# Regrouping the chunk steps of a scan kernel, and moving one product of a recurrence to GpSimd

## The chip, the cores and the metric

The kernel runs on the 8 cores of one Trainium2 chip. Each core works on 8 of the 64 images and exchanges nothing with the others. The metric is the time in microseconds of the slowest core. A core has a matrix engine (TensorE, PE in the profile; PEld is its weight load), VectorE (DVE), ScalarE (ACT), GpSimd (POOL) and SyncE (SP), each with a queue of its own that it works off in order, held together by semaphores.

## The reference

Input `x` is (64, 64, 32, 32): images, channels, rows, columns. Three layers follow each other, each with a normalisation ahead of it and a residual sum behind it.

1. A diagonal recurrence. The image is skewed so that step `n` works on one of 63 anti-diagonals:

```python
gates = W0 @ shift(h) + W1 @ h + b + itos(x[:, n])     # i, g, f, o
c_new = sigmoid(f) * c + sigmoid(i) * tanh(g)
h_new = c * sigmoid(o)                                 # the old c
```

2. A state-space scan (Mamba-like) over 1024 tokens, forwards and backwards: a projection, a short convolution, step sizes `dt`, and a scan in chunks. Within a chunk the output is `(decay * (C B^T)) @ x`; across chunks a state is carried: `y += (C * decay) @ state`, `state = state * decay + B^T x`. Then a skip, a gate `silu(z)`, a root-mean-square norm and an output projection.

3. A mixture of 8 experts of which each token uses two.

## The kernel before

**Recurrence.** 63 diagonals (`DIAGS`), one step each, all images of a core side by side: 128 partitions (two halves of 64 channels) by `N` columns, with `N` = 128 in the first 32 steps and then 4 less in each. TensorE adds four terms into PSUM for each of the gates o, i, f and g: a bias, the input, and two taps of `h`, each as 64x64 tiles (`tiles`, L424). In every step it first waits for `c` (`c_ready`), adds bias and input of all four gates, waits for `h`, and adds the taps, o and i first, then f and g. ScalarE takes o as soon as it is there (L785), then f and i in one instruction over two PSUM banks (L788), then tanh of g, which shares a bank with i (L789). VectorE does the rest, five instructions: `h` (L1056), `f*c` (L1059), `i*g` in two halves (L1064), and the sum `c` (L1067). GpSimd adds `h` to the image as the residual (L1336). From step 36 on VectorE does one small instruction of the weights' set-up behind each step.

The waits of an instruction are written ahead of it. For `h` they are written in this order:

```python
dve.wait_ge(gate_done, 3 * n + 1)
dve.wait_ge(gate_mm, 4 * n + 1)
if n:
    dve.wait_ge(c_ready, n)
```

**Four passes over pairs of images.** Layers 2 and 3 run over pairs of images, four times. A pass has a front (`front`), which is laid out over steps `j` by the hand-written table `SCHED`, and chunk steps (`chunks`). In the front, 40 fills go through four PSUM banks (`FB`): 4 `bc`, 8 `x`, 8 `z`, 8 `e`, 4 `bt`, 8 `xt`; TensorE fills a bank (L506, L511, L513, L516, L520), ScalarE or VectorE reads it (L836 for `z`). Between them run the steps of layer 3 of the pair before (the second norm L1075 to L1100, `turn_experts` L457, the routing, the experts). `own_rows` (L851) makes `U`, the rows of the decays, four times over, once for each stream.

**Chunk steps.** A stream is an image with a direction, so a pass has four (`NST`, index `q`; `e` is the direction); each has 8 chunks (`NCH`, index `k`) of 128 tokens. For each `k`: `decays` (L672 with contraction over 128 rows, most of them zero for a given stream, then the mask in two column tiles, L674), exponential on ScalarE (L962), `scores` (L685) into bank 4, their product on VectorE (L1290), `outputs` (within the chunk L697, and with the carried state L702), `states` (L712), skip and state update on VectorE (L1298, L1305, L1307), the gate on GpSimd (L1400). TensorE's order for a chunk is: decays of `k+1`, outputs of direction 0, states 0, outputs of direction 1, scores 0 of `k+1`, states 1, scores 1 of `k+1`. VectorE's order is the four products of `k`, then skip and states of `k`. Behind the quarters of a chunk the first norm and the turns of the next pair are placed (`begin`, `BEHIND`); the last pass has no next pair.

Of the kernel before, what the change touches and what calls it, by code (L numbers as in the profile page):

```python
# [7 lines left out]
BF16 = mybir.dt.bfloat16  # L8
# [4 lines left out]
P = 128  # L13
# [103 lines left out]
def build(nc, d, out):  # L117
    with ExitStack() as ctx:
# [13 lines left out]
        cols, acol, ones_di = sb("cols", [P, C_END]), sb("acol", [P, 1]), sb("ones_di", [P, C])  # L132
        biasrow, ones_bf = sb("biasrow", [P, 2 * NE], BF16), sb("ones_bf", [P, Q], BF16)
# [33 lines left out]
        GG, IG = [carve(COLS) for _ in range(2)], carve(COLS)  # L167
# [21 lines left out]
        U = carve(NST * T // 2).bitcast(BF16).rearrange("p (q t) -> p q t", q=NST)  # L189
# [42 lines left out]
        h_ready, c_part, c_ready, resid_done = sem("h_ready"), sem("c_part"), sem("c_ready"), sem("resid_done")  # L232
        spilled, pads_done = sem("spilled"), sem("pads_done")
        cleared, gb_step = sem("cleared"), sem("gb_step")
# [21 lines left out]
        u_done = signal("u_done", NST)  # L256
# [9 lines left out]
        y_mm, st_mm, st_done = signal("y_mm", NST * NCH), signal("st_mm", 2 * NCH), signal("st_done", NST * NCH)  # L266
# [27 lines left out]
        SETUP = 16  # L294
# [32 lines left out]
        GATE_AT = {GATE_O: (0, 1, 0, 0), GATE_F: (2, 2, 0, 0), GATE_I: (3, 2, 0, 1), GATE_G: (3, 2, COLS, 1)}  # L327
# [78 lines left out]
        def _(pe):  # L406
# [21 lines left out]
            for n in range(DIAGS):  # L428
# [21 lines left out]
            pe.wait_ge(gate_done, 3 * DIAGS)  # L450
# [42 lines left out]
            def fill(t, j):  # L493
                what, b, u, e = fills[j]
                if j >= FB:
                    await_(pe, read_by[j - FB][0], t, read_by[j - FB][1])
# [15 lines left out]
                elif what == "z":  # L512
                    ins = mm(o, wz[:, e, :], xs[:, c0 + e:c0 + e + HALF], start=True, stop=True)  # L513
                elif what == "e":
                    await_(pe, u_done, t, 2 * e + b + 1)
                    ins = mm(o, sele[:, 2 * e + b, :], U[:, 2 * e + b, us], start=True, stop=True)  # L516
# [148 lines left out]
            def decays(t, k):  # L665
# [4 lines left out]
                for q in range(NST):  # L670
                    c = chunk(q, k)
                    mm(ps[:, q, :], U[:, q, Q * c:Q * c + Q], V[:, c, :, :], start=True, stop=False, skip_group_check=True)  # L672
# [16 lines left out]
            def outputs(t, k, e):  # L689

                c, bank = chunk(2 * e, k), 6 + e
                for q in (2 * e, 2 * e + 1):
                    ys = slice(Q * (q % 2), Q * (q % 2) + Q)
                    await_(pe, m_done, t, NST * k + q + 1)
                    for h in range(HEADS):
                        hs = slice(32 * h, 32 * h + 32)
                        ins = mm(ps[hs, bank, ys], XDT[:, q, c, hs], LMS[k % 2][:, q, h, :], start=True, stop=k == 0,  # L697
                                 skip_group_check=True, tile_position=(0, 32 * h))
                    if k:
                        for h in range(HEADS):  # L700
                            hs = slice(32 * h, 32 * h + 32)
                            ins = mm(ps[hs, bank, ys], ST[hs, q, :], ED[hs, q, Q * c:Q * c + Q], start=False,  # L702
                                     stop=True, skip_group_check=True, tile_position=(32 * h, 32 * h))
# [823 lines left out]
```

## Time and profile before

| | us |
|---|---|
| median of 3 runs (717.88 to 719.28) | 718.0 |
| time of the profiled execution | 719.08 |
| its span on the slowest core (core 4) | 717.0 |
| TensorE busy | 602.4 |
| VectorE busy | 457.5 |
| ScalarE busy | 335.9 |
| GpSimd busy | 189.6 |

The profile is of one execution, on its slowest core; the eight cores lie between 711.0 and 717.0 us. Busy time is summed over a span whose parts differ, so the rows further below are read part by part. Matmuls overlap in TensorE's pipeline: the distance from the start of one group to the start of the next says what a group costs, not its busy time.

### The profile page before, as it was taken

To read this page: it belongs to the slowest core of one execution; us is meant where nothing else is said; L and a number is where in the kernel's file an instruction comes from. 1 tells how busy PE (TensorE), PEld (TensorE's weight loads), DVE (VectorE), ACT (ScalarE), POOL (GpSimd) and SP (SyncE) were. 2 spreads that over 40 slices of the span, in tenths; PEclk is the share of its full clock that TensorE was granted. 3 is DMA by queue.
4 is the path that set the end of the run, shared out by engine and by line. 5 is a ranking of instruction groups with operands and counts; after the bars stand their busy time and mean duration, and the time that the engine had idled before them with its cause. 6 is when DMAs were issued, how large, how long until landed. Compare 5 with 4: busy or idle time off the path is not lost.

```text
span 716.9 us, 19755 instructions; the slowest of 8 cores (711.0 to 717.0 us)
## 1 busy us (share of the span) xinstructions
PE 602.4 (84%) x8516; PEld 329.9 (46%) x8516; DVE 457.5 (64%) x1019; ACT 335.9 (47%) x647; POOL 189.6 (26%) x255
## 2 busy tenths in 40 slices
PE   0089997738979999899999998999999899998257
PEld 0077776622455543464545344455534454553142
DVE  0758888535457665767676485776757587663544
ACT  0244444245753559660445877243578633334100
POOL 0101232100543430612533033243311523441100
PEclk9999999757999999979999998999999889999659
DMA  8100001110401000520110052010004111000021
GB/s 231 65 3 5 4 5 49 37 42 16 102 1 31 3 2 1 117 59 1 30 32 2 2 117 59 2 31 2 2 2 100 39 39 30 3 3 2 0 59 30
DMA packets 10023, 24.39 MB, mean 34 GB/s; under 512 B 2360, under 2 KB 5584, under 8 KB 8912
## 3 DMA queue, kind: packets, MB, share of 16 engines
q1 hardware_dynamic: 8400, 21.57, 12.4%
q10 hardware_dynamic: 1536, 1.55, 0.8%
q8 instruction: 67, 1.10, 0.7%
q14 instruction: 20, 0.16, 0.1%
HBM read 6.87 MB, written 3.67 MB: 15 GB/s over the span
## 4 chain that ended last, share of the span: by engine, by line
PE 63%; DVE 19%; ACT 9%; issue 5%; ACTq 2%; DMA 1%; DVEq 0%; POOLq 0%; POOL 0%
PE ps L511 6%; PE ps L697 6%; PE ps L702 5%; PE ps L672 5%; PE ps L685 5%; PE ps L424 5%; PE ps L612 4%; PE ps L513 4%; PE ps L674 4%; PE ps L531 4%; DVE sb_work L1064 3%; PE ps L596 3%; PE ps L506 3%; PE ps L712 2%; PE ps L457 2%
## 5 line engine op out<-in xcount | busy, mean ns | idle before, releaser
L962 ACT ACTIVATE sb_work<-ps 128x512 f32<-128x512 f32 x128 | 71.6, 596 | 85.2 <-PE ps L674 85.1
L424 PE MATMUL ps<-sb_work 64*64 64x4 f32 (+31 forms) x3024 | 87.3, 256 | 4.4 <-issue 4.4
L1290 DVE TENSOR_TENSOR sb_work<-sb_work,ps 128x512 f32<-128x512 f32 x128 | 79.9, 680 | 3.8 <-PE ps L685 3.8
L1400 POOL TENSOR_TENSOR sb_work<-sb_work 128x256 f32<-128x256 f32 x64 | 46.5, 726 | 130.7 <-DVE sb_work L1298 130.7
L424 PEld LDWEIGHTS ps<-sb_work 64*64 64x64 f32 x3024 | 75.2, 147 | 7.1 <-issue 4.8
L1298 DVE SCALAR_TENSOR_TENSOR sb_work<-sb_work,sb_cols,ps 128x256 f32<-128x256 f32 x64 | 30.7, 480 | 65.3 <-PE ps L712 65.3
L1349 POOL TENSOR_TENSOR sb_work<-sb_work,sb_hdelta 128x512 bf16<-128x512 f32 x32 | 37.3, 1200 | 112.0 <-DVE sb_work L1136 112.0
L1384 POOL TENSOR_TENSOR sb_work<-sb_work 128x256 f32<-128x256 f32 x64 | 45.4, 732 | 46.3 <-DVE sb_work L1169 46.3
L511 PE MATMUL ps<-sb_work,sb_wc 128*128 128x512 f32 x128 | 57.3, 597 | 0.0
L697 PE MATMUL ps<-sb_work 128*32 128x128 f32 x1024 | 52.6, 284 | 3.1 <-DVE sb_work L1290 3.1
L1239 DVE TENSOR_TENSOR sb_work<-sb_work,ps 128x512 f32<-128x512 f32 x64 | 41.1, 683 | 21.7 <-PE ps L596 21.7
L672 PE MATMUL ps<-sb_work 128*128 128x512 bf16 x128 | 49.8, 389 | 0.2
L1336 POOL TENSOR_TENSOR sb_work<-sb_work 128x4 f32<-128x4 f32 (+31 forms) x63 | 22.6, 358 | 101.9 <-DVE sb_work L1056 101.9
L702 PE MATMUL ps<-sb_work 32*32 32x128 f32 x896 | 47.8, 283 | 0.0
L685 PE MATMUL ps<-sb_work 32*128 32x128 f32 x256 | 45.2, 296 | 2.5 <-DVE sb_work L1169 2.5
L457 PE MATMUL ps<-sb_ident,sb_work 128*128 128x128 f32 x128 | 24.5, 339 | 22.6 <-DVE sb_work L1100 18.8
L836 ACT ACTIVATE sb_work<-ps,sb_cols 128x512 f32<-128x512 f32 x48 | 31.2, 683 | 16.8 <-PE ps L511 14.6
L513 PE MATMUL ps<-sb_work,sb_wz 128*128 128x512 f32 x64 | 34.2, 686 | 5.7 <-ACT sb_work L836 5.7
L685 PEld LDWEIGHTS ps<-sb_work 32*128 32x128 f32 x256 | 33.0, 185 | 12.6 <-issue 5.6
L674 PE MATMUL ps<-sb_mask,sb_ident_bf 128*64 128x256 bf16 x256 | 38.4, 297 | 0.0
L511 PEld LDWEIGHTS ps<-sb_work,sb_wc 128*128 128x128 f32 x128 | 23.4, 189 | 31.6 <-issue 30.9
L898 ACT ACTIVATE sb_work<-ps 128x512 f32<-128x512 f32 x8 | 4.8, 597 | 69.3 <-PE ps L612 69.3
(171 smaller groups left out, 1065.6 us busy)
## 6 DMA issues: line engine op xcount, KB each, us to landing
sb_work<-sb_work SPq DMA_DIRECT2D x48, 256.0 KB, 4.7
out<-sb_work SPq DMA_DIRECT2D x8, 256.0 KB, 3.2
sb_work<-t_scratch SPq DMA_DIRECT2D x3, 512.0 KB, 4.1
sb_work<-in_x SPq DMA_DIRECT2D x4, 256.0 KB, 7.7
sb_work<-in_x ACTq DMA_DIRECT2D x4, 256.0 KB, 6.5
t_scratch<-sb_work SPq DMA_DIRECT2D x1, 768.0 KB, 5.0
sb_reset<-in_reset SPq DMA_DIRECT2D x1, 512.0 KB, 7.7
sb_work<-in_share_of SPq DMA_DIRECT2D x1, 512.0 KB, 7.9
```

The source lines that it names most:

```text
L424: ins = mm(to, w, rhs[rows], start=start, stop=stop, skip_group_check=True, tile_position=(C * h, C * (h ^ GATE_AT[g][3])))
L511: ins = mm(o, wc[:, e, jj, 0:DI], xs[:, a:a + HALF], start=jj == 0, stop=jj == 1)
L513: ins = mm(o, wz[:, e, :], xs[:, c0 + e:c0 + e + HALF], start=True, stop=True)
L672: mm(ps[:, q, :], U[:, q, Q * c:Q * c + Q], V[:, c, :, :], start=True, stop=False, skip_group_check=True)
L674: ins = mm(ps[m:m + MB, q, :].rearrange("p (h t) -> p h t", h=HEADS)[:, :, m:m + MB], ident_bf[:, m:m + MB], mask[:, q // 2, :, :], start= ...
L685: ins = mm(ps[:, 4, Q * q:Q * q + Q], BCS[p0:p0 + 32, b, Q * c:Q * c + Q], C4[p0:p0 + 32, q, Q * c:Q * c + Q], start=True, stop=True, tile ...
L697: ins = mm(ps[hs, bank, ys], XDT[:, q, c, hs], LMS[k % 2][:, q, h, :], start=True, stop=k == 0, skip_group_check=True, tile_position=(0, 3 ...
L702: ins = mm(ps[hs, bank, ys], ST[hs, q, :], ED[hs, q, Q * c:Q * c + Q], start=False, stop=True, skip_group_check=True, tile_position=(32 * ...
L962: do(LMS[k % 2][:, q, :, :], ps[:, q, :].rearrange("p (h t) -> p h t", h=HEADS), ACT.Exp, bias=0.0).then_inc(exp_done.sem, 1)
L1290: tt(LM[:, q, :, :], LM[:, q, :, :], ps[:, 4, Q * q:Q * q + Q].unsqueeze(1).to_broadcast([P, HEADS, Q]), ALU.mult).then_inc(m_done.sem, 1)
L1384: tt(hv(XDEC[:, k % 2, 2 * e:2 * e + 2, :]), hv(XDT[:, 2 * e:2 * e + 2, c, :]), ZT[:, c, 2 * e:2 * e + 2, HEADS:2 * HEADS].unsqueeze(3).to ...
L1400: tt(SZ[:, qs, cs], SZ[:, qs, cs], XC[:, qs, cs], ALU.mult).then_inc(yg_done.sem, 1)
```

## The change

- Recurrence: each gate has a PSUM bank to itself, four for even and four for odd steps. ScalarE takes o, i, f, g in four instructions. Its sigmoid of f goes to a tile `SF` in SBUF, GpSimd multiplies it by `c` into `FC`, and VectorE keeps `h`, the two halves of `i*g` (now into PSUM) and the sum. TensorE waits in two places: for o and i on `ig_done`, for f and g on `c_ready`. The waits of `h` are written with `c_ready` first.
- Chunk steps: within-chunk outputs of all four streams stand together, then all states, then all outputs with the carried state; scores run two chunks ahead and decays three; VectorE does the products of `k+1` ahead of skip and states of `k`.
- `decays` contracts over a stream's own 32 rows, so the four streams are four row tiles; `U` is made once. A set-up instruction (`ucol`) is added for it.
- The `z` fills contract over 64 rows, so the fills of the two directions are two row tiles and are issued as a pair.

```diff
-        GATE_AT = {GATE_O: (0, 1, 0, 0), GATE_F: (2, 2, 0, 0), GATE_I: (3, 2, 0, 1), GATE_G: (3, 2, COLS, 1)}
+        GATE_AT = {GATE_O: (0, 4, 0, 0), GATE_F: (1, 4, 0, 0), GATE_I: (2, 4, 0, 1), GATE_G: (3, 4, 0, 1)}
...
-                if n >= 2:
-                    pe.wait_ge(c_ready, n - 1)
                 for two in GATE_ORDER:
+                    if n >= 2:
+                        pe.wait_ge(*((ig_done, 2 * (n - 1)) if two == GATE_ORDER[0] else (c_ready, n - 1)))
                     for g in two:
-                        tiles(n, None, g, ones_bf[:, 0:N], N, g != GATE_G, False)
-                for two in GATE_ORDER:
+                        tiles(n, None, g, ones_bf[:, 0:N], N, True, False)
...
-                if j >= FB:
-                    await_(pe, read_by[j - FB][0], t, read_by[j - FB][1])
+                if j >= FB and (what != "z" or e == 0):
+                    ahead = j - FB + (what == "z")
+                    await_(pe, read_by[ahead][0], t, read_by[ahead][1])
...
-                    ins = mm(o, wz[:, e, :], xs[:, c0 + e:c0 + e + HALF], start=True, stop=True)
+                    rows = slice(C * e, C * e + C)
+                    ins = mm(o, wz[rows, e, :], xs[rows, c0 + e:c0 + e + HALF], start=True, stop=True,
+                             skip_group_check=True, tile_position=(rows.start, 0))
...
-                    mm(ps[:, q, :], U[:, q, Q * c:Q * c + Q], V[:, c, :, :], start=True, stop=False, skip_group_check=True)
+                    c, rows = chunk(q, k), stream(q)
+                    mm(ps[:, q, :], U[rows, Q * c:Q * c + Q], V[rows, c, :, :], start=True, stop=False, skip_group_check=True,
+                       tile_position=(rows.start, 0))
+                for q in range(NST):
                     for m in range(0, Q, MB):
...
                 if e:
                     await_(pe, g_half, t, k + 1)
+                elif k:
+                    await_(pe, m_done, t, NST * k)
...
-                scores(t, 0, 0)
                 decays(t, 0)
-                scores(t, 0, 1)
+                for e in range(2):
+                    scores(t, 0, e)
+                decays(t, 1)
+                for e in range(2):
+                    scores(t, 1, e)
+                decays(t, 2)
                 for k in range(NCH):
...
+                    for q in range(NST):
+                        within(t, k, q)
+                    await_(pe, xdec_done, t, 2 * k + 2)
+                    for e in range(2):
+                        states(k, e)
+                    begin(behind, 4 * k)
+                    if k:
...
+                        for q in range(NST):
+                            carried(k, q)
                     begin(behind, 4 * k + 1)
+                    if k + 2 < NCH:
+                        for e in range(2):
+                            scores(t, k + 2, e)
                     begin(behind, 4 * k + 2)
+                    if k + 3 < NCH:
+                        decays(t, k + 3)
                     begin(behind, 4 * k + 3)
...
-                act.wait_ge(gate_mm, 4 * n + 4)
-                fi = ps[:, 2 + 2 * par:4 + 2 * par, 0:N]
-                do(fi, fi, ACT.Sigmoid, bias=0.0).then_inc(gate_done, 1)
-                do(GG[par][:, 0:N], ps[:, 3 + 2 * par, COLS:COLS + N], ACT.Tanh, bias=0.0).then_inc(gate_done, 1)
+                act.wait_ge(gate_mm, 4 * n + 2)
+                do(ps[:, 4 * par + 2, 0:N], ps[:, 4 * par + 2, 0:N], ACT.Sigmoid, bias=0.0).then_inc(gate_done, 1)
+                act.wait_ge(gate_mm, 4 * n + 3)
+                do(SF[par][:, 0:N], ps[:, 4 * par + 1, 0:N], ACT.Sigmoid, bias=0.0).then_inc(gate_done, 1)
+                act.wait_ge(gate_mm, 4 * n + 4)
+                do(GG[par][:, 0:N], ps[:, 4 * par + 3, 0:N], ACT.Tanh, bias=0.0).then_inc(gate_done, 1)
...
-                for q in range(NST):
-                    do(U[:, q, :], REM, ACT.Identity, scale=col(C_UA + q), bias=col(C_UB + q)).then_inc(u_done.sem, 1)
+                do(U, REM, ACT.Identity, scale=ucol[:, 0:1], bias=ucol[:, 1:2]).then_inc(u_done.sem, 1)
...
-                dve.wait_ge(gate_done, 3 * n + 1)
-                dve.wait_ge(gate_mm, 4 * n + 1)
                 if n:
                     dve.wait_ge(c_ready, n)
+                dve.wait_ge(gate_done, 4 * n + 1)
+                dve.wait_ge(gate_mm, 4 * n + 1)
...
-                    dve.wait_ge(gate_done, 3 * n + 2)
-                    tt(sf, sf, c, ALU.mult).then_inc(c_part, 1)
-                    dve.wait_ge(gate_done, 3 * n + 3)
+                    dve.wait_ge(gate_done, 4 * n + 4)
...
-                    dve.wait_ge(c_part, 3 * n + 3)
+                    dve.wait_ge(ig_done, 2 * n + 2)
+                    dve.wait_ge(fc_done, n + 1)
                     dve.wait_ge(h_ready, n)
-                    tt(c_new, sf, IG[:, 0:N], ALU.add).then_inc(c_ready, 1)
+                    tt(c_new, ig, FC[:, 0:N], ALU.add).then_inc(c_ready, 1)
...
+                for q in range(NST):
+                    times_scores(0, q)
                 for k in range(NCH):
                     for q in range(NST):
+                        if k + 1 < NCH:
+                            times_scores(k + 1, q)
...
-                        await_(dve, st_mm, t, 2 * k + e + 1)
+                        if k:
+                            await_(dve, y_mm, t, 2 * (k - 1) + e + 1)
...
+                if n < DIAGS - 1:
+                    s0, s1 = span(n)
+                    if n:
+                        pool.wait_ge(c_ready, n)
+                    pool.wait_ge(gate_done, 4 * n + 3)
+                    tt(FC[:, 0:G4 * (s1 - s0)], SF[n % 2][:, 0:G4 * (s1 - s0)], Cs[n % 2][:, G4 * s0:G4 * s1], ALU.mult).then_inc(fc_done, 1)
```

The new functions `within`, `carried` and `states` are the loops of the old `outputs` and `states`, split at the carried state; the exponential of chunk `k` on ScalarE now waits for `within` of `k-2` (`ya_mm`), and what is placed behind a chunk's quarters on ScalarE stands one chunk later in its queue.

## Rows read from the trace of the kernel before

**Rows 1.** Windows: length, busy of PE, PEld, DVE, ACT, POOL (instructions); granted clock; DMA.

```profile
38.36:146.00 107.64, 92.68 (x3528) 78.54 (x3528) 81.84 (x332) 44.52 (x187) 22.32 (x62) 0.95 0.06 17
...
342.10:397.40 55.30, 54.54 (x916) 28.98 (x920) 39.08 (x87) 26.92 (x48) 23.00 (x32) 1.00 0.08 21
...
601.60:656.60 55.00, 53.29 (x896) 27.40 (x896) 34.18 (x82) 21.09 (x36) 23.03 (x33) 0.97 0.05 12
...
432.00:435.00 3.00, 2.57 (x4) 1.23 (x5) 1.05 (x1) 2.52 (x5) 2.32 (x3) 0.68 0.00 0
```

**Rows 2.** Timeline, PE: one chunk step; start, duration, engine, line.

```profile
370.00 0.42 PE L697 MATMUL ps<-sb_work 128*32 128x128 f32 x8
...
370.36 0.42 PE L702 MATMUL ps<-sb_work 32*32 32x128 f32 x8
...
370.71 0.71 PE L685 MATMUL ps<-sb_work 32*128 32x128 f32 x4
...
371.35 0.33 PE L712 MATMUL ps<-sb_work 128*32 128x32 f32 x16
...
372.25 0.39 PE L672 MATMUL ps<-sb_work 128*128 128x512 bf16 x1
...
372.57 0.30 PE L674 MATMUL ps<-sb_mask,sb_ident_bf 128*64 128x256 bf16 x2
...
372.80 0.39 PE L672 MATMUL ps<-sb_work 128*128 128x512 bf16 x1
```

**Rows 3.** Timeline, PE: the first chunk, which has no carried state.

```profile
347.89 0.65 PE L697 MATMUL ps<-sb_work 128*32 128x128 f32 x16
...
348.36 0.31 PE L712 MATMUL ps<-sb_work 128*32 128x32 f32 x16
```

**Rows 4.** Timeline: a full diagonal of the recurrence, from one h to its c.

```profile
65.86 0.29 DVE L1056 TENSOR_TENSOR sb_work<-sb_work,ps 128x128 f32<-128x128 f32 x1 [0.20 <-DVE sb_work L1067]
...
66.91 0.26 ACT L785 ACTIVATE ps<-ps 128x128 f32<-128x128 f32 x1 [0.69 <-PE ps L424]
...
67.41 0.37 ACT L788 ACTIVATE ps<-ps 128x256 f32<-128x256 f32 x1 [0.23 <-PE ps L424]
...
67.69 0.27 ACT L789 ACTIVATE sb_work<-ps 128x128 f32<-128x128 f32 x1
...
68.14 0.61 DVE L1064 TENSOR_TENSOR sb_work<-ps,sb_work 64x128 f32<-64x128 f32 x2
...
68.78 0.29 DVE L1067 TENSOR_TENSOR sb_work<-ps,sb_work 128x128 f32<-128x128 f32 x1
```

**Rows 5.** Timeline, DVE: skip and state update of a direction, then four products.

```profile
365.05 0.48 DVE L1298 SCALAR_TENSOR_TENSOR sb_work<-sb_work,sb_cols,ps 128x256 f32<-128x256 f32 x1 [1.20 <-PE ps L712]
...
365.77 2.47 DVE L1290 TENSOR_TENSOR sb_work<-sb_work,ps 128x512 f32<-128x512 f32 x4
```

**Rows 6.** Page, costliest groups: busy us, mean ns of one, idle before.

```profile
L962 ACT ACTIVATE sb_work<-ps 128x512 f32<-128x512 f32 x128 | 71.6, 596 | 85.2 <-PE ps L674 85.1
```

**Rows 7.** Timeline of a front: z fills, the norm behind them, turning to experts.

```profile
430.74 1.06 ACT L794 ACTIVATE sb_work<-sb_work 128x1024 f32<-128x1024 f32 x1 [2.14 <-DVE sb_work L1081]
...
432.43 7.12 PE L513 MATMUL ps<-sb_work,sb_wz 128*128 128x512 f32 x12 [1.90 <-ACT sb_work L836]
...
436.45 1.22 DVE L1100 SCALAR_TENSOR_TENSOR sb_work<-sb_work 128x1024 f32<-128x1024 f32 x1 [3.40 <-POOL sb_work L1357]
...
439.60 0.60 PE L457 MATMUL ps<-sb_ident,sb_work 128*128 128x128 f32 x4
```

**Rows 8.** Groups by line and shape, 86 to 98 us: busy us, mean ns of one.

```profile
L1336 POOL TENSOR_TENSOR sb_work<-sb_work 128x128 f32<-128x128 f32 x1 | 0.5, 528 | 1.2 <-DVE sb_work L1056 1.2
```

**Rows 9.** ScalarE by line and shape, 180 to 200 us.

```profile
L851 ACT ACTIVATE sb_work<-sb_work,sb_cols 128x1024 bf16<-128x1024 f32 x4 | 4.6, 1231 | 0.0
L836 ACT ACTIVATE sb_work<-ps 128x512 f32<-128x512 f32 x8 | 4.6, 598 | 1.3 <-PE ps L513 1.3
```

**Rows 10.** Chain that ended last, first front: start, us, what.

```profile
190.43 7.02 PE ps L513 x16
```

More of the change, by code:

```diff
@@ L166, in build @@
         Cs = [carve(COLS) for _ in range(2)]
-        GG, IG = [carve(COLS) for _ in range(2)], carve(COLS)
+        GG, SF = ([carve(COLS) for _ in range(2)] for _ in range(2))
+        FC = carve(COLS)
         BVS = carve(2 * NGATE * C + PARTS)
@@ L687, in scores, with within, carried, states @@
                 ins.then_inc((g_mm if e else g_half).sem, 1)
[L689 to L703, printed above, removed]
+            def within(t, k, q):
+                c, bank, ys = chunk(q, k), 6 + q // 2, slice(Q * (q % 2), Q * (q % 2) + Q)
+                await_(pe, m_done, t, NST * k + q + 1)
+                for h in range(HEADS):
+                    hs = slice(32 * h, 32 * h + 32)
+                    ins = mm(ps[hs, bank, ys], XDT[:, q, c, hs], LMS[k % 2][:, q, h, :], start=q % 2 == 0, stop=k == 0,
+                             skip_group_check=True, tile_position=(0, 32 * h))
+                ins.then_inc(ya_mm.sem, 1)
+            def carried(k, q):
+                c, bank, ys = chunk(q, k), 6 + q // 2, slice(Q * (q % 2), Q * (q % 2) + Q)
+                for h in range(HEADS):
+                    hs = slice(32 * h, 32 * h + 32)
+                    ins = mm(ps[hs, bank, ys], ST[hs, q, :], ED[hs, q, Q * c:Q * c + Q], start=False,
+                             stop=True, skip_group_check=True, tile_position=(32 * h, 32 * h))
+                if q % 2:
                     ins.then_inc(y_mm.sem, 1)
-            def states(t, k, e):
+            def states(k, e):
                 c, bank = chunk(2 * e, k), 6 + e
@@ L734, in chunks @@
                         await_(pe, st_done, t, NST * k)
+                    elif before is not None:
+                        await_(pe, outs_done, before, 2)
+                    for q in range(NST):
[5 more added lines that the diff above has]
+                    if k:
                         if k == 1:
@@ L737, in chunks @@
                                 await_(pe, way, t, 2)
-                    elif before is not None:
-                        await_(pe, outs_done, before, 2)
-                    await_(pe, xdec_done, t, 2 * k + 2)
-                    outputs(t, k, 0)
-                    begin(behind, 4 * k)
-                    states(t, k, 0)
+                        for q in range(NST):
+                            carried(k, q)
                     begin(behind, 4 * k + 1)
-                    outputs(t, k, 1)
-                    if k + 1 < NCH:
-                        scores(t, k + 1, 0)
+                    if k + 2 < NCH:
+                        for e in range(2):
+                            scores(t, k + 2, e)
                     begin(behind, 4 * k + 2)
-                    states(t, k, 1)
-                    if k + 1 < NCH:
-                        scores(t, k + 1, 1)
+                    if k + 3 < NCH:
+                        decays(t, k + 3)
                     begin(behind, 4 * k + 3)
@@ L954, in chunks @@
             def chunks(t, before, behind):
-                for k in range(NCH):
+                for k in range(NCH + 1):
                     for q in range(NST):
-                        await_(act, seg_mm, t, NST * k + q + 1)
-                        if k >= 2:
-                            await_(act, y_mm, t, NST * (k - 2) + q + 1)
-                        elif k == 0 and before is not None:
-                            await_(act, scaled, before, NUNIT)
-                        do(LMS[k % 2][:, q, :, :], ps[:, q, :].rearrange("p (h t) -> p h t", h=HEADS), ACT.Exp, bias=0.0).then_inc(exp_done.sem, 1)
-                        for f in SQUARES.get(4 * k + q, ()):
+                        if k < NCH:
+                            await_(act, seg_mm, t, NST * k + q + 1)
+                            if k >= 2:
+                                await_(act, ya_mm, t, NST * (k - 2) + q + 1)
+                            elif k == 0 and before is not None:
+                                await_(act, scaled, before, NUNIT)
+                            do(LMS[k % 2][:, q, :, :], ps[:, q, :].rearrange("p (h t) -> p h t", h=HEADS), ACT.Exp, bias=0.0).then_inc(exp_done.sem, 1)
+                        quarter = 4 * (k - 1) + q
+                        for f in SQUARES.get(quarter, ()):
                             f(t)
                         if behind is not None:
-                            for f in BEHIND.get(4 * k + q, ()):
+                            for f in BEHIND.get(quarter, ()):
                                 f(behind, t)
```

49 lines of the change are left out of this document (27 added, 22 removed).

## The prediction

> **What bounds the kernel now.** I read the windows by stage first. The recurrence takes 107.6 us, each of the three chunk stages with a next pair 55.3 us (one of them is shown), the last one 55.0 us, so 220.9 us in all [rows 1]. In a chunk stage TensorE is busy 54.5 of 55.3 us at the full clock (1.00, 2.4 GHz), VectorE 39.1, ScalarE 26.9, GpSimd 23.0: there TensorE's own queue sets the time. In the recurrence no engine is full, so I read it as a chain of waits.
>
> The timeline of a chunk step shows what TensorE spends; distances from start to start count. Decays of a stream: 0.32 us from L672 to the mask, 0.23 to the next L672, so 0.55 and for four streams 2.20. Outputs: 0.36 within the chunk (L697), 0.35 carried (L702), for four streams 2.84. Scores 0.64 per direction (L685). States 0.26 per direction (L712) [rows 2]. A chunk with carried state sums to 2.20 + 2.84 + 1.28 + 0.52 = 6.8 us; eight of them, with a shorter first one, the start and the turns, make up the 55.
>
> Two streams of L697 with nothing between them take 0.47 us, 0.235 each [rows 3], against 0.36 where L702 follows each. Four column tiles of 128 columns do run at once, and 0.12 us is paid at each change of tile shape. Of 6.8 us about 2 is such changes: eight in decays, eight in outputs, one at scores.
>
> For the recurrence I read one full diagonal from `h` to the `c` that it makes. `h` ends at 66.15. Sigmoid of o starts 0.76 later, that of f and i 1.26 later (the taps of f and g stand behind those of o and i). Tanh of g ends at 67.96, `i*g` runs 68.14 to 68.75, the sum 68.78 to 69.07. In between VectorE does the next `h` and `f*c`. The sum follows `i*g` after 0.03 us; its wait for that is written first. `h` starts 0.20 us after the sum, a wait that is written third [rows 4]. I take 0.03 for the wait that an instruction carries and 0.20 for one that stands ahead of it. The next `h` but one starts at 69.27, so a step takes (69.27 - 65.86)/2 = 1.71 us.
>
> **The change, part by part.** *Chunk steps.* By the same rows a chunk now costs TensorE: within 4 x 0.235 = 0.94, states 0.26, a change of shape 0.10, carried 0.94 + 0.10, together 2.3. Then scores, 2 x 0.64 plus the wait of direction 1 on direction 0 (`g_half`), which `states` used to cover and nothing covers now. The trace has no price for it: at least the 0.07 by which L685's 0.71 exceeds its 0.64, at most that and 0.20; I take 0.15, nearer to a carried wait, so 1.45. Then decays: the masks of four streams in one shape are 4 x 0.11 + 0.12 = 0.55; the four L672 cost 0.32 if the row tiles run at once, 4 x 0.21 + 0.11 = 0.95 if one after another. No row shows full-width row tiles. The nearest is L702, whose 32x32 tiles lie in different rows and columns and run four at a time like L697. I take 0.32 and keep 0.95 for the range. Decays are then 0.87 instead of 2.20, the chunk 4.6 instead of 6.8.
>
> The Trainium skill (TensorE: Matmul & The Clock Gate, Part 3) gives a gain of 3.07 for four row tiles of 32 rows and 512 columns. By that, as an estimate, the four take 0.28 and not 0.21, and 32 chunks together 2 us more; no row here shows it.
>
> Next to be late is VectorE. Four products take 2.48 us, skip and states of a direction 0.72 [rows 5], so 3.9 per chunk. The next within waits for skip and states of this chunk, and those for carried: 2.3 + 1.45 and the waits, about 4.1. Scores and decays (2.3) fit under that partly, so TensorE's 4.6 rules in the middle, and the chain of 4.1 at the end, where none are left. The start is dearer. Decays and scores of chunk 0 take 2.4, their products end at 5.0, scores of 1 at 6.45, decays of 2 at 7.3: the first within comes at 7.4, not at 5.8 as before (347.89 against 342.10, [rows 1, 3]). Products of 1 end at 9.0, scores of 2 at 10.5, decays of 3 at 11.4, and so the second within starts at 11.5.
>
> Last stage: 11.5, four chunks at 4.6, two at 4.1, 2.3 for the last: 40.2 against 55.0, **-14.8**. In the other three the first norm of the next pair stands in VectorE's and ScalarE's queues, 39.1 - 34.2 = 4.9 us on VectorE [rows 1]. ScalarE's square in it (L794) waits for VectorE's centring and now stands ahead of the exponentials of chunk 4, 4 x 0.6 = 2.3 pipelined [rows 6], without which the decays of 5 can't start: two products 1.25, mean and centring 2.6, square 1.1, exponentials 2.3, decays 0.9, 8.1 from the skip of chunk 1, some 7.8 from the within of chunk 2. From chunk to chunk I get 5.1, 7.8, 4.6, 5.4, 5.7, 4.1 and 2.3 (0.6 for a turn, 1.2 and 2.2 for the norm's later parts where they are longer than 4.6 or 4.1) behind a start of 11.9: 46.9 against 55.3, **-8.4** each. TensorE pauses 2 to 3 us in the second of these. In a front a pause of 1.90 us [rows 7] was followed by a window with a mean granted clock of 0.68 [rows 1], between the levels of 1.2 and 2.4 GHz. I charge 1.5 us for this in each of the three, between nothing and 3. Chunk stages: 3 x (-8.4 + 1.5) - 14.8 = **-35.5**.
>
> *Recurrence.* The o taps are as before, so o ends 0.76 + 0.26 = 1.02 after `h`; `h` now carries the wait for `c`, and that for o stands ahead of it: +0.20 + 0.29, a loop of 1.51. The other loop spans two steps. f starts at 1.26 and ends at 1.52 (one bank, as o), GpSimd starts at 1.72 after a wait ahead of it and multiplies for 0.53, its time for a residual of that size [rows 8], VectorE's sum starts at 2.45 by another such wait. On the other path g ends at 1.69 and `i*g` at 2.33, so GpSimd is last by 0.09. Sum 0.29, `h` 0.03 + 0.29: 3.06, 1.53 per step instead of 1.71: -0.18 in 32 full steps, -5.8. In the shorter ones all this shrinks and VectorE has the set-up too (one small instruction more, `ucol`, priced like a sum, 0.3 at most); I take -0.11 for 30 steps, -3.2. Together **-9.0**. Bounds: 0, with both of GpSimd's waits at 0.4, and -15, with VectorE's 0.29 for `f*c` and 0.17 of its gap gained in every step but the shortest. GpSimd's residual stands behind the product in its queue and ends 2.8 after `h`, before the step that overwrites it. No DMA is moved.
>
> The Trainium skill (GPSIMD Engine Reference, section 4.1) says that elementwise work with two inputs belongs on VectorE, GpSimd being about 2 times slower. The trace agrees in size, 0.53 against 0.29 for VectorE's sum of the same shape.
>
> *Fronts.* Three of `U`'s four instructions leave ScalarE, 3 x 1.23 us [rows 9]; in the last three fronts it then waits longer for the centring (2.14 already [rows 7]), so nothing. Of the z pair, in the first front, z took 7.0 [rows 10] and is then paced by ScalarE, 8 x 0.60 = 4.8 [rows 9]: **-2.1**. In the others z holds up `turn_experts`, which starts at 439.60 though its input (L1100) is there at 437.67 [rows 7]: at most -1.9. As TensorE pauses longer ahead of z and the clock was low there, I take -1.3 between that and nothing: **-3.9**.
>
> Sum: 719.1 (profiled) - 35.5 - 9.0 - 6.0 = 668.6. The profiled execution is 1.1 us above the median of the runs, so **668**.
>
> **The rivals.** *Row tiles one after another:* 0.63 us more for each chunk's decays; in the last stage all of it counts (5), in the others where VectorE isn't last (3 each): 14, 682. For it: L672 at full width is all that the trace shows. Against: L702.
>
> *GpSimd holds up `c`:* the recurrence stays at 1.71, 677. It needs 0.35 us more on GpSimd's path per two steps. The skill's rule above points here. Against: 0.20 is counted for each wait already.
>
> *VectorE and ScalarE in turn hold the chunk stages:* the wait behind the norm spreads to later chunks, and a stage takes 51: 4 x 4.2 = 17 instead of 35.5, 686. For it: VectorE's 39.1 is close to the 46.9.
>
> *The clock:* the pauses drop TensorE to 1.2 GHz and it does not come back within the chunk stages. TensorE's 4.6 per chunk then doubles. Where more than 50.5/(32 x 4.6) = 0.34 of the chunk steps run so, the kernel is slower than before; at a half it is 668 + 74 = 742. For it: the 0.68 above. Against: 1.00 through the chunk stage before, and the array is fed for more of the time in the new order.
>
> **How the numbers follow.** Forecast 0.60 (its own range 653 to 680), row tiles 0.12, GpSimd 0.10, VectorE and ScalarE 0.12, the clock 0.06. 648 takes in the recurrence's -15, the fronts' bound, no charge for the clock and 5 us of pauses that don't come; 692 the third rival with some of the first. Outside lie the clock and tails of the others, 0.15. A measurement tells 0.2% (1.4 us) from no change: faster 0.93, within 0.02, slower 0.05.
>
> **What would show it.** Right: chunk stages of 45 to 49 us and a last one near 40; four L672 starting within 0.05 us of each other; four streams of L697 in 0.94; a diagonal of 1.5 us with GpSimd's product ending within 0.2 of `i*g`; `turn_experts` 1 to 2 us after L1100's start instead of 3. Wrong: L672 starts 0.21 apart, `i*g` long over when the sum starts, a granted clock under 0.9 in a chunk stage, or VectorE without pauses there.

## The result, and the profile after

The changed kernel takes 687.3 us (median of three runs) against 718.6; the ratio is 0.958, 95% interval 0.953 to 0.963. A fourth run took 719.8 us, with four of its cores at a granted clock of 0.80 and the others at 0.88 to 0.89; such slow runs are left out of every time and ratio here. The profiled execution took 686.8 us, its span 685.0. Forecast were 668, a gain of 50.5; the profiled gain is 32.3. The direction and the place of the gain came as forecast, about two thirds of its size. Rows and lengths below are of the slowest core of a run; where that core could mislead, the mean of all eight, which the profile keeps, stands beside it.

The stages of the changed kernel, in the columns of [rows 1]: the recurrence, then the four chunk stages.

```profile
39.05:142.92 103.87, 90.80 (x3528) 81.76 (x3528) 69.06 (x271) 48.10 (x252) 44.61 (x125) 0.94 0.06 18
207.86:261.63 53.77, 47.41 (x916) 35.44 (x920) 38.44 (x85) 25.90 (x47) 22.11 (x31) 0.78 0.04 12
334.43:386.42 51.99, 45.27 (x916) 34.79 (x920) 38.35 (x85) 26.19 (x48) 22.12 (x31) 0.84 0.08 23
459.35:511.35 52.00, 44.65 (x932) 32.80 (x934) 39.94 (x91) 27.36 (x50) 23.55 (x33) 0.90 0.05 13
581.40:624.40 43.00, 39.04 (x891) 30.20 (x895) 32.60 (x76) 18.79 (x35) 22.10 (x31) 0.88 0.06 15
```

The column to read is the granted clock: 0.78 to 0.90, where [rows 1] has 1.00 and 0.97. The stages lost 1.5 to 3.3 us, not 6.9, and the last one 12.0 instead of 14.8.

TensorE's timeline of the last stage (start, duration) shows chunks at both levels: first the start of the stage, then the first chunk, from its within (L706) to the next, at 1.2 GHz, then the steady chunk at 2.4 GHz. States are L726, carried L715, scores L694, decays L677, masks L681; the first chunk has no carried outputs.

```profile
581.40 0.39 PE L677 MATMUL ps<-sb_work 32*128 32x512 bf16 x4 [0.26 <-DVE sb_work L1194]
581.72 0.63 PE L681 MATMUL ps<-sb_mask,sb_ident_bf 128*64 128x256 bf16 x8
...
589.65 1.94 PE L706 MATMUL ps<-sb_work 128*32 128x128 f32 x32
...
595.78 1.94 PE L706 MATMUL ps<-sb_work 128*32 128x128 f32 x32
```

```profile
601.12 1.08 PE L706 MATMUL ps<-sb_work 128*32 128x128 f32 x32
...
602.43 1.08 PE L715 MATMUL ps<-sb_work 32*32 32x128 f32 x32
603.43 1.14 PE L694 MATMUL ps<-sb_work 32*128 32x128 f32 x5
604.22 0.39 PE L677 MATMUL ps<-sb_work 32*128 32x512 bf16 x2
...
605.05 0.63 PE L681 MATMUL ps<-sb_mask,sb_ident_bf 128*64 128x256 bf16 x8
605.61 1.08 PE L706 MATMUL ps<-sb_work 128*32 128x128 f32 x32
606.51 0.48 PE L726 MATMUL ps<-sb_work 128*32 128x32 f32 x32
606.91 1.08 PE L715 MATMUL ps<-sb_work 32*32 32x128 f32 x32
```

At full clock a steady chunk takes 4.49 us (601.12 to 605.61; forecast 4.6). The first chunk took 6.13 us at half clock; at full clock it takes 4.04, as the first experiment shows. The next windows tell when the clock falls: behind pauses of TensorE. The first fence is the start of the second stage, the other its third chunk, in which VectorE does the mean and the centring of the next pair between its products.

```profile
336.00:338.00 2.00, 1.51 (x17) 0.97 (x16) 2.00 (x3) 1.28 (x4) 2.00 (x2) 1.00 0.98 248
338.00:340.00 2.00, 0.66 (x8) 0.50 (x4) 1.45 (x3) 1.94 (x4) 1.66 (x3) 1.00 0.03 10
340.00:342.00 2.00, 1.94 (x26) 1.22 (x29) 0.99 (x2) 0.00 (x0) 0.00 (x0) 0.92 0.00 0
342.00:344.00 2.00, 2.00 (x65) 1.82 (x57) 1.60 (x4) 1.54 (x4) 0.00 (x0) 0.50 0.03 8
```

```profile
358.00:360.00 2.00, 0.00 (x1) 0.00 (x1) 2.00 (x4) 1.22 (x2) 0.00 (x0) 1.00 0.13 53
360.00:362.00 2.00, 1.57 (x12) 1.13 (x12) 1.85 (x7) 1.79 (x4) 1.58 (x3) 1.00 0.04 8
362.00:364.00 2.00, 2.00 (x28) 1.34 (x28) 1.99 (x4) 0.05 (x1) 1.00 (x2) 0.54 0.00 0
```

TensorE is busy 0.66 of 2 us while it waits for exponentials and products, and two us later it runs at 0.50. Before, the first eight us of this stage (342 to 350) had 1.92 to 2.00 of every 2 us busy, and 1.00 throughout. There the wide decays stood where the pause is now.

In the recurrence, the full diagonals answer to [rows 4]: ScalarE's o (L805) two steps apart, and between them GpSimd's `f*c` (L1374), `i*g` (L1088), the sum (L1092), `h` (L1082).

```profile
69.63 0.26 ACT L805 ACTIVATE ps<-ps 128x128 f32<-128x128 f32 x1 [0.51 <-PE ps L427]
...
70.48 0.46 POOL L1374 TENSOR_TENSOR sb_work<-sb_work 128x128 f32<-128x128 f32 x1 [0.60 <-ACT sb_work L809]
70.54 0.63 DVE L1088 TENSOR_TENSOR ps<-ps,sb_work 64x128 f32<-64x128 f32 x2
...
71.21 0.29 DVE L1092 TENSOR_TENSOR sb_work<-ps,sb_work 128x128 f32<-128x128 f32 x1
...
71.53 0.29 DVE L1082 TENSOR_TENSOR sb_work<-sb_work,ps 128x128 f32<-128x128 f32 x1
...
72.58 0.26 ACT L805 ACTIVATE ps<-ps 128x128 f32<-128x128 f32 x1 [0.45 <-PE ps L427]
```

Two steps take 2.95 us here, 1.475 each, but they are a short pair: the 32 full steps fell from 56.4 to 51.1 us, from 1.76 to 1.60 each (forecast 1.53). The other 30 went from 49.1 to 50.3. In the mean of the eight cores it is 56.3 to 51.2 and 48.3 to 48.5, so the shorter steps stayed as they were.

In the second front the turning to experts (L459) starts 1.28 us after the norm's last step (L1125), no longer 3.15 as in [rows 7]. How much of this is due to the change is said under *Fronts* below.

```profile
302.11 1.09 PE L459 MATMUL ps<-sb_ident,sb_work 128*128 128x128 f32 x8
```

```profile
300.83 1.22 DVE L1125 SCALAR_TENSOR_TENSOR sb_work<-sb_work 128x1024 f32<-128x1024 f32 x1 [3.40 <-POOL sb_work L1400]
```

### The profile page after: what moved, and what is told of

It is laid out like the page before. It is cut to its first block, busy times and chain, and to the rows that moved or that the text cites. A ratio compares the mean times of both kernels' runs of the same rounds, so it can differ in the third digit from the quotient of the medians.

```text
span 685.0 us, 19839 instructions; the slowest of 8 cores (675.4 to 685.0 us)
## 1 busy us (share of the span) xinstructions
PE 543.7 (79%) x8516; PEld 341.7 (50%) x8516; DVE 443.2 (65%) x958; ACT 321.3 (47%) x698; POOL 211.1 (31%) x317
## 4 chain that ended last, share of the span: by engine, by line
PE 58%; DVE 21%; ACT 10%; issue 5%; POOL 2%; ACTq 2%; DMA 1%; POOLq 0%; DVEq 0%
PE ps L427 12%; PE ps L514 7%; PE ps L694 6%; DVE sb_work L1316 5%; PE ps L706 4%; PE ps L617 4%; PE ps L536 4%; PE ps L509 3%; PE ps L601 3%; PE ps L715 2%; PE ps L681 2%; PE ps L459 2%; DVE sb_work L1106 2%; DVE sb_work L1194 2%; DVE sb_work L1100 1%
## 5 line engine op out<-in xcount | busy, mean ns | idle before, releaser
L984 ACT ACTIVATE sb_work<-ps 128x512 f32<-128x512 f32 x128 | 67.2, 600 | 73.7 <-PE ps L706 63.4
L427 PE MATMUL ps<-sb_work 64*64 64x36 f32 (+31 forms) x3024 | 89.8, 256 | 11.0 <-issue 10.3
L694 PE MATMUL ps<-sb_work 32*128 32x128 f32 x256 | 52.6, 332 | 17.3 <-DVE sb_work L1316 15.5
L694 PEld LDWEIGHTS ps<-sb_work 32*128 32x128 f32 x256 | 38.9, 215 | 31.2 <-DVE sb_work L1316 19.1
L1374 POOL TENSOR_TENSOR sb_work<-sb_work 128x128 f32<-128x128 f32 (+30 forms) x62 | 24.6, 397 | 75.1 <-ACT sb_work L811 46.6
L706 PE MATMUL ps<-sb_work 128*32 128x128 f32 x1024 | 43.2, 321 | 4.4 <-DVE sb_work L1334 4.4
L1088 DVE TENSOR_TENSOR ps<-ps,sb_work 64x128 f32<-64x128 f32 (+30 forms) x124 | 33.4, 269 | 18.8 <-ACT sb_work L811 14.9
L459 PE MATMUL ps<-sb_ident,sb_work 128*128 128x128 f32 x128 | 25.6, 349 | 24.1 <-DVE sb_work L1125 20.4
L706 PEld LDWEIGHTS ps<-sb_work 128*32 128x32 f32 x1024 | 32.1, 128 | 13.1 <-issue 6.4
L805 ACT ACTIVATE ps<-ps 128x128 f32<-128x128 f32 (+31 forms) x63 | 14.8, 236 | 48.5 <-PE ps L427 48.5
L427 PE MATMUL ps<-sb_ones_bf,sb_work 64*64 64x128 bf16 (+31 forms) x504 | 30.7, 218 | 8.1 <-ACT sb_work L798 6.3
L919 ACT ACTIVATE sb_work<-ps 128x512 f32<-128x512 f32 x8 | 4.8, 598 | 68.4 <-PE ps L617 68.4
```

What stands on the lines that cost most here:

```text
L427: ins = mm(to, w, rhs[rows], start=start, stop=stop, skip_group_check=True, tile_position=(C * h, C * (h ^ GATE_AT[g][3])))
L459: t = nc.tensor.transpose(dst[:, Q * (k % KH):Q * (k % KH + 1)], src[:, Q * k:Q * k + Q], ident[:])
L694: ins = mm(ps[:, 4, Q * q:Q * q + Q], BCS[p0:p0 + 32, b, Q * c:Q * c + Q], C4[p0:p0 + 32, q, Q * c:Q * c + Q], start=True, stop=True, tile ...
L984: do(LMS[k % 2][:, q, :, :], ps[:, q, :].rearrange("p (h t) -> p h t", h=HEADS), ACT.Exp, bias=0.0).then_inc(exp_done.sem, 1)
L1088: tt(ig[mine], gate(GATE_I, n, h, N), GG[par][other, 0:N], ALU.mult).then_inc(ig_done, 1)
```

## The experiments

A stage's length below runs from its first decays to the start of its last carried outputs. Before: 54.0, 54.0, 54.0, 53.0. Changed: 52.7, 50.9, 48.5, 42.3. Ratios are to the kernel before.

**Keeping TensorE at work at the start of a stage.**

```diff
+    def feed(n):                      # into a free bank, read by nobody
+        for _ in range(n):
+            mm(ps[:, 5, :], ident_bf[:], mask[:].rearrange("p d h t -> p (d h t)"), start=True, stop=True, ...)
...
+    if before is None:                # the first stage
+        feed(6)
...
     decays(t, 0)
     for e in range(2): scores(t, 0, e)
+    feed(3)
     decays(t, 1)
+    feed(6)
...
```

> The changed kernel, with idle matmuls of 512 columns into a free PSUM bank in the waits at the start of a chunk stage: three behind the first scores, six behind the second decays, and six ahead of the first stage. They add work and take none away. If the clock is the cause, the stretches at half clock at the start of the four stages (17, 9, 8 and 10 us long) go. A chunk took 6.1 us at half clock and 4.5 at full, so a quarter of such a stretch is lost: 4.5, 2.4, 2.0 and 2.6 us, 11 in all, less some 2 for the idle matmuls: 9 us faster than the changed kernel, granted clock over 0.95 in the last stage. If the chain over VectorE and ScalarE sets the start, the stages keep their length or grow by up to 2 us each, whatever the clock.

Ratio 0.940 (0.937 to 0.943), 673.9 us: 13 below the changed kernel, more than the 9 expected. Stages: 47.4, 48.8, 47.5, 38.6. The windows of the first and the last stage:

```profile
205.65:254.10 48.45, 42.90 (x924) 32.25 (x924) 38.18 (x85) 25.90 (x47) 22.10 (x31) 0.93 0.05 14
...
570.32:610.00 39.68, 37.00 (x905) 28.02 (x905) 32.82 (x77) 18.74 (x35) 22.09 (x31) 1.00 0.06 16
```

TensorE is given work and the kernel gets faster; the last stage is at 1.00. The clock is shown as the largest part of the shortfall: 12 us in the four stages (194.4 to 182.3). The first chunk of the last stage, now at the full clock:

```profile
577.82 1.08 PE L706 MATMUL ps<-sb_work 128*32 128x128 f32 x32
...
579.68 1.14 PE L694 MATMUL ps<-sb_work 32*128 32x128 f32 x5 [0.49 <-DVE sb_work L1324]
...
581.86 1.08 PE L706 MATMUL ps<-sb_work 128*32 128x128 f32 x32
```

It takes 4.04 us for 6.13 at half clock. The expectation set 6.1 against 4.5, the steady chunk, which has carried outputs, and so took a quarter of the stretches at half clock as lost. Like for like it is a third, 15 of their 44 us, and 13 after the 2 that the idle matmuls were to cost: what was measured.

**The place of the norm.** First alone, then with the idle matmuls.

```diff
-    c_mean=9, c_centre=9, ... c_square=11,
+    c_mean=11, c_centre=11, ... c_square=15,
```

> The changed kernel, with VectorE's mean and centring of the next pair's norm placed behind skip and states of the third chunk instead of between its products, and ScalarE's square of it one chunk later. If the pause of TensorE in the third chunk (2.3 us, 357.7 to 360.0) and the half clock behind it come from the place of the norm, the three stages that have one lose 2 to 4 us each, 6 to 11 in all. If VectorE's work as a whole is what is short, the pause only moves to a later chunk and the sum stays within 2 us.

> The idle matmuls at the start of the stages and the later place of the norm together. Where the clock no longer falls at the start, what the norm's place is worth can be read alone: if its pause of 2.3 us and the fall of the clock behind it go, the three stages with a norm fall from 47.4, 48.8 and 47.5 us (decays of the first chunk to carried of the last) to 44 to 46, 6 to 10 us in all: 664 to 668. If VectorE's work as a whole is short there, they stay within 1 us each: 671 to 676.

Alone: 0.952 (0.950 to 0.954), not separated from the changed kernel's interval; stages 51.5, 48.3, 49.9, 43.7, with the half clock still at their starts. With the matmuls: 0.929 (0.927 to 0.932), 667.8 us; stages 44.8, 44.8, 46.3, 38.6. So with the clock held at the starts, the norm's place, and the fall of the clock behind it, are worth 7.8 us in three stages (143.7 to 135.9). The total, 6.1 below the idle matmuls alone, is at the lower end of what was expected. VectorE's busy time was the same in both, 38.2 us: it was the order of its work, not the sum.

**The gates' bias as a column of ScalarE.**

```diff
-    tiles(n, None, g, ones_bf[:, 0:N], N, True, False)
...
-    do(SF[par][:, 0:N], ps[:, 4 * par + 1, 0:N], ACT.Sigmoid, bias=0.0)
+    do(SF[par][:, 0:N], ps[:, 4 * par + 1, 0:N], ACT.Sigmoid, bias=bcol[:, 1:2])
```

> The changed kernel, with the bias of the gates given to ScalarE as a column instead of by TensorE: eight matmuls and eight weight loads less in every diagonal, 96 instructions instead of 112, none of them on the path behind h. If the later diagonals are held up by the rate at which TensorE gets its instructions (stalls that nothing in the profile explains, about 10 us in the recurrence, one each 3.7 to 4.3 us), these stalls go down to nearly nothing and the recurrence falls from 103.9 to 95 to 99 us. If they are held up by the engines' waits, it stays within 1 us of 103.9. The bias is now added in full precision; the result is otherwise the same.

TensorE's waits from 92 to 136 us (us in total, times, longest), those that nothing in the profile explains: before, changed, with the column.

```profile
PE ps L424 <- issue: 4.2, 6, 1.0
```

```profile
PE ps L427 <- issue: 10.1, 12, 1.6
```

```profile
PE ps L428 <- issue: 2.3, 4, 1.2
```

The last 30 steps fell from 50.3 to 43.9 us (48.5 to 43.0 in the mean of the eight cores). The instructions left out stand ahead of TensorE's wait for `h`; in the step at 114.3 us of the changed kernel TensorE had been done with them for 0.09 us when the taps began. Steps of over 1.8 us fell from 12 to 3 of the 30. The first 32 grew from 51.1 to 52.9 (51.2 to 52.6). The time of the kernel, 0.957 (0.952 to 0.962), does not show the gain: its first three stages lay longer at half clock, 54.0, 52.3 and 52.3. A sigmoid of f costs more with a column; the rows are of the changed kernel and of this one, from 69 to 92 us:

```profile
L809 ACT ACTIVATE sb_work<-ps 128x128 f32<-128x128 f32 x14 | 3.9, 279 | 0.3
```

```profile
L814 ACT ACTIVATE sb_work<-ps,sb_bcol 128x128 f32<-128x128 f32 x14 | 5.2, 371 | 0.0
```

The Trainium skill (ScalarE: Activation LUTs, What ACT_TABLE_LOAD costs) says that each pointer operand of an activation adds about 93 ns. The 92 ns here agree. So the column was then used from diagonal 32 on alone:

> The idle matmuls, and the bias as a column of ScalarE from diagonal 32 on only; in the first 32 diagonals TensorE adds it as in the changed kernel, since a sigmoid with a column bias took 0.33 to 0.38 us instead of 0.26 to 0.28 and these 32 steps grew from 51.1 to 52.9 us with it. By the supply theory the first 32 steps are back at 51 and the later ones at 44 (their stalls that nothing explains gone), so the recurrence at 95: 667 in all, 7 below the idle matmuls alone. If the gain of the column bias was something other than TensorE's supply, it goes with the change of the first half, and the sum is 673.

0.928 (0.925 to 0.930), 666.8 us, 7 below the idle matmuls alone, as expected; the last 30 steps took 42.7 us. The first 32 took 54.4 on this core, with eight unexplained waits, 3.4 us, in them; but in the mean of the eight cores it is 52.0, and eight kernels with the changed recurrence have means of 51.2 to 52.2. So they did come back.

**The recurrence alone.** The kernel before with `GATE_AT`, the waits, ScalarE's four gates and GpSimd's product of the diff.

> The kernel before, with the recurrence of the changed kernel and nothing else of it. By the two traces the recurrence is 4 us shorter and nothing else moves: 714.5, ratio 0.994. By the prediction on record it would be 9 us, ratio 0.987. If the changed recurrence only wins because VectorE has other work behind it, or the clock of the first front falls with it, 0.998 to 1.002.

0.990 (0.987 to 0.994), so 4.4 to 9.6 us: no change is excluded, the other two expectations lie at its ends. By the trace the first 32 steps took 50.9 us, the others 48.7 against 49.1: 5.9 in all, nearly all of it in the full steps; in the mean of the eight cores 4.3, all of it there.

**f*c on VectorE again.**

```diff
+    dve.wait_ge(gate_done, 4 * n + 3)
+    tt(FC[:, 0:N], SF[par][:, 0:N], c, ALU.mult).then_inc(fc_done, 1)
     dve.wait_ge(gate_done, 4 * n + 4)
...
-    tt(FC[:, 0:G4 * (s1 - s0)], SF[n % 2][:, 0:G4 * (s1 - s0)], ...)       # GpSimd
```

> The changed kernel with f*c on VectorE again (from the tile of sigmoid f to FC, ahead of i*g), all else as changed. By the prediction GpSimd's product frees VectorE of 0.29 us: with it back, i*g starts later in the 32 full steps, by 0.05 to 0.29, and these steps go from 51.1 to 53 to 58 us; the shorter ones, held up by TensorE's supply, stay. If GpSimd holds up c, it is the other way round: 51 or less. If the order of the waits of h alone made the gain, no change.

0.965 (0.960 to 0.970), first 32 steps 53.7; the ratio's interval overlaps with the changed kernel's. The eight cores tell more: 51.8 to 53.7, mean 53.0, against means of 51.2 to 52.2 in the eight kernels with GpSimd's product. So the product is worth 1 to 2 us of the 5 that the full steps gained. The rest lies in the banks, ScalarE's four gates and the order of the waits, which no run here tells apart.

**One half of the chunk change without the other.** `no_rows` has the new order with `U` in four copies and the decays over 128 rows; `no_order` the row tiles in the old order; the last holds the clock in that.

```diff
-    mm(ps[:, q, :], U[rows, Q * c:Q * c + Q], V[rows, c, :, :], ..., tile_position=(rows.start, 0))
+    mm(ps[:, q, :], U[:, q, Q * c:Q * c + Q], V[:, c, :, :], start=True, stop=False, skip_group_check=True)
```

> The changed kernel without the row tiles: U in four copies, the decays over 128 rows with each stream's mask behind them, in the new order of the chunk. If TensorE's decays set the steady chunk, it grows from 4.5 by 1.3 to 5.8 us and the stages by 5 to 8 each, 20 to 30 in all, less what a busier TensorE keeps of its clock (up to 10): 700 to 712. If VectorE sets the stages, within 5 us of the changed kernel.

> The changed kernel with the order of the chunk steps of before (outputs of a direction together, scores and decays one chunk ahead), but with the row tiles, the z pair and the new recurrence. TensorE's 55 us of a stage lose 8 times 1.3 for the decays, 44 are left, and the old order was never without work at the full clock. If the regrouping itself brings the rest of the gain (the changes of tile shape, 0.12 each, six or more saved per chunk), the stages lie at 46 to 50 us and the kernel near the changed one, 680 to 695. If the regrouping mostly pays with pauses and half clock what it saves in shapes, this order is the better one: stages of 44 to 46, 665 to 675. If TensorE then waits in the old order too (VectorE's 39 us, chain from scores to states), stages of 50 or more and 700.

> The changed kernel with the old order of the chunk steps, and six idle matmuls behind the first scores and decays of a stage and ahead of the first stage. It tells what the new order is worth when the clock is held in both: with the new order the kernel with idle matmuls took 674. If the new order only pays for itself at a steady clock, as the steady chunk of 5.5 us in the old order and 4.5 in the new one says, the old order with the clock held is 690 to 696 (701.5 less what four starts cost, 4 times 1.5 to 2.5). If the old order lost its gain to the clock alone, it comes near 675.

New order, wide decays: 1.000 (0.998 to 1.002). The steady chunk is 5.92 us, as the terms say (4.6 + 1.33) and below the 6.70 measured before (6.8 by the prediction's sum):

```profile
633.66 1.08 PE L703 MATMUL ps<-sb_work 128*32 128x128 f32 x32
...
639.58 1.08 PE L703 MATMUL ps<-sb_work 128*32 128x128 f32 x32
```

But the stages take 61.4, 57.6, 57.9 and 49.0 us: the start of the new order, which runs three chunks' decays and two chunks' scores ahead (the first within comes 10.4 to 15.4 us after the first decays, before 5.2), and the norm's pauses cost more than the steady chunks save. So without the row tiles the gain is gone; this lies above the expected 700 to 712.

Old order, row tiles: 0.975 (0.973 to 0.977), 701.5 us, with stages of 58.1, 53.0, 53.0 and 49.0, as the third expectation had it. Its steady chunk is 5.53 us, and TensorE waits 3.6 us for VectorE's products (the window of the second stage, at 0.91):

```profile
337.77:391.90 54.13, 48.43 (x920) 28.05 (x923) 39.23 (x88) 25.84 (x48) 22.79 (x32) 0.91 0.08 22
```

Its clock falls at the starts too (0.57 in the mean from 340 to 352 us), where [rows 1] has none of it: the narrow decays are enough to bring it about, without the new order. With the clock held at the starts: 0.962 (0.960 to 0.964), 690.6 us, against 673.9 for the new order held the same way. From the recurrence alone (0.990), the order by itself adds 7 us, the row tiles by themselves take 11, both together 23 (the z pair is in all three).

**All of it.**

> The changed kernel with the idle matmuls at the start of the stages, the later place of the norm, and the column bias from diagonal 32 on. If the three are independent, the gains add: 674 by the first, 6 for the second, 7 for the third: 661, ratio 0.920. If they overlap in the clock, 664 to 667.

> The same with idle matmuls in the waits of the first front (22, 7 and 7) and of the last stage (28 ahead of the turn to the experts, 18 ahead of the shares) as well; there both kernels, before and changed, run some 35 us each at half clock. If TensorE's own work in these stretches is on the path, 3.6 us of raw dt, 6.9 of the first fills and 4 of the router run at twice the speed: 6 to 10 us less, 651 to 656. If the path there is VectorE's and ScalarE's, within 2 us of the kernel without them.

0.921 (0.919 to 0.923), 662.0 us: the gains add. With the idle matmuls in the first front and the last stage too: 0.913 (0.911 to 0.915), 656.5 us, the fastest kernel of the study, 31 us below the changed one. What came on top, 5.5 us, lies between the two expectations: part of the path there is TensorE's.

## Why the prediction was right in direction and 18 us short in size

By the two profiled executions, with the same boundaries (first decays, last carried outputs):

| step of the sum | forecast | slowest core | mean of eight |
|---|---|---|---|
| recurrence and first front | -11.1 | -4.6 | -7.5 |
| four chunk stages | -35.5 | -20.5 | -23.0 |
| three later fronts | -3.9 | -6.4 | -5.0 |
| behind the last stage | 0 | -0.5 | +0.2 |
| sum | -50.5 | -32.0 | -35.3 |

*The steady chunk* was right: row tiles run at once (0.32 us from the first of the four to the masks, 581.40 to 581.72, not 0.95, so that rival is out), masks 0.56, within 0.90, carried 1.01, 4.49 in all for 4.6. The sum counts the states of one direction only (0.26); nothing came of it, as both took 0.40 with the change of shape, for 0.36. The terms of the last stage add to 40.4, not 40.2, and with the clock held it took 39.7. The first within, forecast at 7.4 us after the first decays, came at 7.25 in the second stage but at 8.25 to 9.9 in the others, and at 7.50 in all four with the idle matmuls. The pause behind the norm is 2.3 us, within the forecast 2 to 3. The Trainium skill's gain of 3.07 (TensorE: Matmul & The Clock Gate, Part 3), by which, as the prediction's estimate has it, the four decays would take 0.07 us more, is not seen in the 0.32: a single full-width one took 0.32 to its mask too [rows 2].

*The charge for the clock failed.* The step read "I charge 1.5 us for this in each of the three": only behind the norm, nothing at the starts, nothing in the last stage. Idle matmuls at the starts alone gave back 12 us in the four stages, which are then 32.7 us shorter than before, for the forecast 35.5. (With the norm moved as well they are 40.5 us shorter, close to the prediction's sum without its charge, 3 x 8.4 + 14.8 = 40.0; that is chance, as the 8.4 holds for the norm's old place.) The start was missed though its numbers stood there: by the prediction's own terms TensorE has work for 5.5 of the first 7.4 us, three decays of 0.87 and two pairs of scores of 1.45. The argument "the array is fed for more of the time in the new order" held for the steady chunks alone. The Trainium skill (TensorE: Matmul & The Clock Gate, A second HAM failure mode: psum-queue depth-cycling) tells of a kernel in which short idle stretches between groups of matmuls make the clock swing between its two levels; the windows above agree.

*The clock rival* had its point of decision wrong. It doubled the 4.6 us. Like for like the first chunk took 6.13 us at half clock and 4.04 at the full one, 1.52 times: TensorE's own work slows down, but 0.49 us of the 4.04 is a wait for VectorE. So the kernel is far on the fast side with mean clocks of 0.78 to 0.90, which are 0.2 to 0.44 of a stage's time at half clock and by the rival's "0.34 of the chunk steps" near the edge. That a granted clock under 0.9 in a chunk stage would show the forecast wrong was right.

*VectorE and ScalarE in turn:* in part. With the clock held at the starts, the norm's order still cost 7.8 us; the forecast had counted its 2 to 3 us pauses and 1.5 for the clock behind each.

*Recurrence.* In full steps -5.3 for -5.8 (-5.1 in the mean of the eight cores): the size was read rightly, but GpSimd's product is 1 to 2 us of it. GpSimd is not last: its product takes 0.46, not 0.53, and ends 0.23 us ahead of `i*g`; the same product took 0.32 on VectorE in the run with it back, so GpSimd is 1.4 times slower here, not the 0.53 against 0.29 of the prediction. In the shorter steps +1.3 for -3.2 (+0.2 in the mean): the term "I take -0.11 for 30 steps" left out TensorE's own rate of taking instructions. Shown is that 16 instructions fewer of 112 a step bring 6.4 us (5.5 in the mean) and take most of the unexplained waits away: in the mean of the cores these 30 steps took 48.2 to 48.9 us in all ten kernels with 112, the one before among them, and 42.3 to 43.0 in the four with 96; that it is the fetching of instructions which stalls TensorE is inferred (nothing else is waited for).

*Fronts.* From the last `h` to the first decays, the first gave 2.6 us in the mean of the eight cores, for 2.1; the slowest core shows only 1.2, its last fills lying in a stretch at half clock (0.57 in the mean from 194 to 202 us). The three later ones gave 6.4, and 5.0 in the mean, for 3.9. But this is not shown as the z pair's own: with the recurrence alone, whose later fronts are those of before, they gave 3.2 in the mean. Its third front, not changed, has the turning (L457) 1.28 us behind the norm's last step (L1102) too:

```profile
431.67 1.09 PE L457 MATMUL ps<-sb_ident,sb_work 128*128 128x128 f32 x8
```

```profile
430.39 1.23 DVE L1102 SCALAR_TENSOR_TENSOR sb_work<-sb_work 128x1024 f32<-128x1024 f32 x1 [3.77 <-POOL sb_work L1366]
```

Over eight cores and three fronts the 3.15 us occur in 20 of 24 before, in 6 with the recurrence alone and in none with the z pair. Before, the mean clock of the 11 us around that step is 0.84 in those 20 and 1.00 in the other four. So the z pair takes away what a fallen clock costs there, and how much that is hangs on the run.

## What to carry to other kernels

When a change makes TensorE's work shorter, look at what that work was covering: a wait that was full of matmuls and is now empty can halve the clock of what follows, and idle matmuls into a free bank, no longer than the wait, are cheap to try. Cost a stage by its start and its interruptions as well as by its steady step, and test the halves of a change apart: here the order alone cost 7 us, the row tiles alone took 11, both took 23. Read all cores of a profile before a small difference is given a cause: before, the second front took 73.7 us on one core and 76.4 on another, at granted clocks of 0.98 and 0.93. In a chain of many tiny instructions, count them: taking instructions off an engine can pay even where it was done with them in time.

## What was not expected

- With pauses in the stages, the cores of one run spread: 675.4 to 685.0 us after, at mean clocks of 0.898 to 0.886; 711.0 to 717.0 before. In the fastest kernel, at 0.944 to 0.955, they lie within 3.9 us. The slowest core sets the time, and it lies 5.7 us above the mean of the eight after, 2.4 before: a swinging clock costs in its stretches, and again in this spread.
- Both kernels run long stretches around the first front and behind the last stage at about 0.51 of the clock (130 to 168 and 638 to 666 us after, 136 to 170 and 669 to 699 before). Idle matmuls in three waits of the one and two of the other gave 5.5 us.
